# Decoder layer on eight cores: layer norm split into raw turn, mean product and row of roots, and large loads issued later

**Profiler page.** How to read it: one execution, slowest core, us unless ns; L and a number is a source line. 1 busy time by engine, 2 the same in 40 slices (tenths; PEclk the granted TensorE clock), 3 DMA queues, 4 the chain that set the end, 5 groups by cost and what they waited for, 6 DMA issues and landing times.

```text
span 48.2 us, 1064 instructions; the slowest of 8 cores (47.4 to 48.2 us)
## 1 busy us (share of the span) xinstructions
PE 42.6 (88%) x387; PEld 36.8 (76%) x387; DVE 25.8 (54%) x84; ACT 25.7 (53%) x88; POOL 7.0 (15%) x25
## 2 busy tenths in 40 slices
PE   1997999999999887996999999999999999999300
PEld 1885979549955766785887789999999999999200
DVE  0008523499980243597880412892698994276520
ACT  0661347389968330009864941199999967620000
POOL 5651960000000040000000031019200000000000
PEclk9999999999999999999999999999999999999997
DMA  0499599999999999998960000000000000000001
GB/s 0 61 342 222 181 270 316 300 337 265 306 357 337 320 326 337 347 340 261 272 172 29 0 0 0 7 7 0 0 0 0 0 0 0 0 14 0 0 0 54
DMA packets 1733, 6.96 MB, mean 144 GB/s; under 512 B 320, under 2 KB 832, under 8 KB 1344
## 3 DMA queue, kind: packets, MB, share of 16 engines
q1 hardware_dynamic: 1440, 6.43, 44.9%
q10 hardware_dynamic: 288, 0.46, 2.7%
HBM read 6.83 MB, written 0.07 MB: 143 GB/s over the span
## 4 chain that ended last, share of the span: by engine, by line
PE 72%; DVE 8%; DMA 8%; issue 2%; ACT 2%; POOL 1%; DVEq 0%; POOLq 0%
PE even L512 17%; PE odd L525 17%; DMA key_in<-key_pack 8%; PE even L375 4%; PE even L467 4%; PE odd L387 3%; DVE nmax L716 3%; PE even L459 3%; PE odd L473 2%; ACT cprobs L603 2%; PE odd L331 2%; PE odd L459 1%; PE even L439 1%; PE even L357 1%; PE odd L316 1%
## 5 line engine op out<-in xcount | busy, mean ns | idle before, releaser
L525 PE MATMUL odd<-expert_in,hid 128*128 128x128 f32 x72 | 9.1, 276 | 0.0
L525 PEld LDWEIGHTS odd<-expert_in,hid 128*128 128x128 f32 x72 | 8.6, 192 | 0.0
L639 ACT ACTIVATE hid<-even,ffn_in 128x128 f32<-128x128 f32 x24 | 6.5, 377 | 1.1 <-PE even L512 1.1
L512 PE MATMUL even<-x3T,expert_in 128*128 128x128 f32 x48 | 6.4, 277 | 0.0
L512 PEld LDWEIGHTS even<-x3T,expert_in 128*128 128x128 f32 x48 | 5.8, 192 | 0.0
L316 PE MATMUL odd<-zeros 128*128 128x128 bf16 x41 | 4.8, 279 | 1.0 <-DVE zeros L654 1.0
L271 POOL TENSOR_TENSOR rstd<-var_eps,minus_half 128x1 f32<-128x1 f32 x4 | 2.2, 549 | 22.3 <-ACT squares L556 20.9
L316 PEld LDWEIGHTS odd<-zeros 128*128 128x128 bf16 x41 | 4.0, 131 | 1.2 <-DVE zeros L654 1.0
L639 ACT ACTIVATE hid<-pre,ffn_in 128x128 f32<-128x128 f32 x12 | 3.6, 387 | 1.1 <-DVE pre L759 1.1
L795 DVE SCALAR_TENSOR_TENSOR acc<-odd,mix,acc 128x128 f32<-128x128 f32 x8 | 2.8, 350 | 2.1 <-PE odd L525 2.0
L603 ACT ACTIVATE cprobs<-even,shift 128x512 f32<-128x512 f32 x2 | 1.4, 682 | 4.1 <-DVE shift L724 4.1
(11 more groups left out here) (185 smaller groups left out, 77.9 us busy)
## 6 DMA issues: line engine op xcount, KB each, us to landing
expert_in<-expert_w SPq DMA_DIRECT2D x3, 1536.0 KB, 16.0
down_b_in<-down_b SPq DMA_DIRECT2D x1, 576.0 KB, 21.4
crows<-ctx_rows SPq DMA_DIRECT2D x1, 416.0 KB, 6.7
cT<-ctxT SPq DMA_DIRECT2D x1, 400.5 KB, 5.7
cross_in<-cross_pack ACTq DMA_DIRECT2D x1, 257.5 KB, 3.9
key_in<-key_pack ACTq DMA_DIRECT2D x1, 194.0 KB, 3.9
x_in<-x_pack SPq DMA_DIRECT2D x1, 128.0 KB, 3.0
wv_in<-w_v SPq DMA_DIRECT2D x1, 64.0 KB, 3.6
```

Source lines behind the costliest of these rows:

```text
L512: last = mm(up_bank[e % 4][:, i * P:(i + 1) * P], up_in(e, i), x3cT[:] if e < UNSCALED else x3T[:], start=True, stop=True)
L525: last = mm(b, hid[:, e % 4, i, :], down_in(e, i), start=(i == 0), stop=(e < E and i == IT - 1))
L639: a.activation(hid[:, e % 4, i, :], pre[:, e, i, :] if e < UNSCALED else up_bank[e % 4][:, i * P:(i + 1) * P], ACT.Gelu, bias=ff("up_b")[: ...
```

**Starting point.**

| what | before |
|---|---|
| median of 3 runs | 49.74 us (49.71 to 49.9) |
| the profiled execution's own time | 49.98 us |
| its span on the slowest core | 48.2 us |
| PE / VectorE / ScalarE / GpSimd busy | 42.6 / 25.8 / 25.7 / 7.0 us |
| x pack, issue to landing | 3.0 us |
| key pack, issue to landing | 3.9 us |
| cross pack, issue to landing | 3.9 us |
| cT / crows, issue to landing | 5.7 / 6.7 us |

**Reference program.**

```python
def _layernorm(x, axis=-1, eps=1e-05):
    m = jnp.mean(x, axis=axis, keepdims=True)
    v = jnp.var(x, axis=axis, keepdims=True)
    return (x - m) / jnp.sqrt(v + eps)

qkv = (x @ w_qkv).reshape(B, T, 3, H, hd)          # x here is _layernorm(x)
scores = jnp.einsum('bhqd,bhkd->bhqk', q, k) * scale
scores = jnp.where(causal[None, None], scores, -jnp.inf)
q_proj = jnp.einsum('bhtd,hd->bht', q[..., :3], dirs)
k_proj = jnp.einsum('bhtd,hd->bht', k[..., :3], dirs)
scores = scores + head_scales[None, :, None, None] * (q_proj[..., :, None] * k_proj[..., None, :])
attn = jax.nn.softmax(scores, axis=-1)
out = jnp.einsum('bhqk,bhkd->bqhd', attn, v).reshape(B, T, C)
return out @ w_out

x = x + attn(_layernorm(x)); x = x + xattn(_layernorm(x), ctx); x = x + ffn(_layernorm(x))
```

**Change tried.** x is turned raw by a product with the identity, and a second product, of the broadcast mean with minus the identity, is added to the same bank. q and k are computed from the centred tiles and multiplied by the roots, which are turned into rows; v takes the root as its scale. The head mask on q becomes two copies of wq with cleared halves and a product for each. SyncE waits for x and the key pack before it issues the context and all that follows, and ScalarE issues the cross pack behind its mask copy.

```diff
@@ -49,10 +49,10 @@
 MASKED = -1.0e30
 UNSCALED = 3
 
-FILL_START, FILL_LOAD, FILL_OWN, FILL_OTHER, FILL_RAW, FILL_ROW, FILL_QX, FILL_EXP, FILL_COPY = 10, 12, 4, 3, 6, 6, 6, 8, 2
+FILL_START, FILL_LOAD, FILL_MEAN, FILL_RAW, FILL_ROW, FILL_QX, FILL_EXP, FILL_COPY = 10, 8, 3, 6, 6, 6, 8, 2
 
 X_PACK = [("x_own", C), ("x_other", C)]
-KEY_PACK = [("wkT", C), ("dirs", C), ("hs", 1), ("seen", 1), ("head_mask", 2), ("wq", C)]
+KEY_PACK = [("wkT", C), ("dirs", C), ("hs", 1), ("seen", 1), ("wq", C)]
 CROSS_PACK = [("woutT", C), ("wqT", C), ("wkT2", P), ("bk", 1), ("bq", 1), ("wvT2", P), ("bv", 1)]
 FFN_PACK = [("gate_w", E), ("gate_b", E), ("up_b", EX * IT)]
 
@@ -127,8 +127,10 @@
 
         bn, mean_var = sb("bn", [P, 2, 6]), sb("mean_var", [P, 2, 2])
         var_eps, rstd = sb("var_eps", [P, 4]), sb("rstd", [P, 4])
-        xc_other = sb("xc_other", [P, C])
-        xn, xnT = sb("xn", [P, 2, C]), sb("xnT", [P, T])
+
+        minus, xcT, roots = sb("minus", [P, P]), sb("xcT", [P, T]), sb("roots", [P, T])
+
+        wq2 = sb("wq2", [P, 2, GROUPS, 2, D])
         x0 = sb("x0", [P, W])
         squares, residual = sb("squares", [P, V]), sb("residual", [P, C])
 
@@ -239,6 +243,9 @@
         def _(sp):
             sp.dma_start(x_in[:], x_pack).then_inc(x_loaded, 16)
             sp.dma_start(wv_in[:], w_v).then_inc(wv_loaded, 16)
+
+            sp.wait_ge(x_loaded, 16)
+            sp.wait_ge(key_loaded, 16)
             sp.dma_start(cT[:], ctxT).then_inc(cT_loaded, 16)
             sp.dma_start(crows[:].rearrange("p j d -> p (j d)"), ctx_rows).then_inc(crows_loaded, 16)
             sp.dma_start(ffn_in[:], ffn_pack).then_inc(ffn_loaded, 16)
@@ -282,11 +289,14 @@
             link(g.memset(ident[:], 0.0))
             diagonal(ident[:], ALU.not_equal, 1.0).then_inc(ident_ready, 1)
             pool.wait_ge(ident_ready, 1)
+            link(g.memset(minus[:], 0.0))
+            diagonal(minus[:], ALU.not_equal, -1.0).then_inc(minus_ready, 1)
             link(g.memset(minus_half[:], -0.5))
+            g.memset(wq2[:], 0.0).then_inc(wq_cleared, 1)
+            rstd_of(0)
+            rstd_of(1)
             g.memset(v[:], 0.0).then_inc(v_cleared, 1)
             pool.wait_ge(v_cleared, 1)
-            rstd_of(0)
-            rstd_of(1)
             g.tensor_copy(x0[:, 0:1], mean_var[:, 0, 0:1]).then_inc(x0_ready, 1)
             link(g.memset(centre[:], -1.0 / C))
             link(diagonal(centre[:, 1:V], ALU.not_equal, 1.0 - 1.0 / C))
@@ -327,28 +337,46 @@
 
 
             pe.wait_ge(ident_ready, 1)
+            pe.wait_ge(x_loaded, 16)
+            mm(bank(6)[:, 0:P], xf("x_own"), ident[:], start=True, stop=False)
+            mm(bank(5)[:, 0:P], xf("x_other"), ident[:], start=True, stop=False)
             pe.wait_ge(key_loaded, 16)
             mm(bank(4)[:, 0:C], kf("wkT"), ident[:], start=True, stop=False)
+            pe.wait_ge(minus_ready, 1)
+            pe.wait_ge(mean_ready, 1)
+            mm(bank(6)[:, 0:P], mean_var[:, 0, 0:1].to_broadcast([P, P]), minus[:], start=False, stop=True
+               ).then_inc(own_turned, 1)
             pe.wait_ge(geo_ready, 1)
             mm(bank(4)[:, 0:C], kf("wkT"), geo[:], start=False, stop=True).then_inc(wkg_filled, 1)
+            fill(FILL_MEAN, 7)
+            pe.wait_ge(mean_ready, 2)
+            mm(bank(5)[:, 0:P], mean_var[:, 1, 0:1].to_broadcast([P, P]), minus[:], start=False, stop=True
+               ).then_inc(other_turned, 1)
             pe.wait_ge(seen_ready, 2)
             for b in range(4):
                 mm(bank(b)[:, P:T], identb[:], masks[:, P:T], start=False, stop=False)
-            fill(FILL_OWN, 7)
-            pe.wait_ge(own_normed, 1)
-            tr(bank(6)[:, 0:P], xn[:, 0, :], ident[:]).then_inc(xn_turned, 1)
-            fill(FILL_OTHER, 7)
-            pe.wait_ge(other_normed, 1)
-            tr(bank(5)[:, 0:P], xn[:, 1, :], ident[:]).then_inc(xn_turned, 1)
+
+            def turn_root(t):
+                pe.wait_ge(rstd_ready, t + 1)
+                tr(bank(7)[:, t * P:(t + 1) * P], rstd[:, t:t + 1].to_broadcast([P, P]), ident[:]).then_inc(roots_filled, 1)
+
+            turn_root(0)
             pe.wait_ge(own_ready, 1)
-            mm(bank(6)[:, 0:P], kf("wq"), xnT[:, 0:P], start=True, stop=True).then_inc(q_filled, 1)
+            pe.wait_ge(wq_ready, 1)
+            for j in range(2):
+                last = mm(bank(6)[:, j * P:(j + 1) * P], wq2[:, j].rearrange("p g a d -> p (g a d)"), xcT[:, 0:P],
+                          start=True, stop=True)
+            last.then_inc(q_filled, 1)
             pe.wait_ge(wkg_ready, 1)
-            mm(bank(4)[:, 0:P], wkg[:], xnT[:, 0:P], start=True, stop=True).then_inc(k_filled, 1)
+            mm(bank(4)[:, 0:P], wkg[:], xcT[:, 0:P], start=True, stop=True).then_inc(k_filled, 1)
             pe.wait_ge(other_ready, 1)
-            mm(bank(5)[:, 0:P], wkg[:], xnT[:, P:T], start=True, stop=True).then_inc(k_filled, 1)
+            mm(bank(5)[:, 0:P], wkg[:], xcT[:, P:T], start=True, stop=True).then_inc(k_filled, 1)
+            pe.wait_ge(roots_ready, 1)
+            turn_root(1)
             pe.wait_ge(wv_loaded, 16)
-            mm(bank(7)[:, 0:C], xnT[:, 0:P], wv_in[:], start=True, stop=True)
-            mm(bank(7)[:, C:2 * C], xnT[:, P:T], wv_in[:], start=True, stop=True).then_inc(v_filled, 1)
+            pe.wait_ge(roots_ready, 2)
+            mm(bank(7)[:, 0:C], xcT[:, 0:P], wv_in[:], start=True, stop=True)
+            mm(bank(7)[:, C:2 * C], xcT[:, P:T], wv_in[:], start=True, stop=True).then_inc(v_filled, 1)
 
 
             def score_head(n):
@@ -360,7 +388,6 @@
             pe.wait_ge(k_ready, 2)
             for n in range(GROUPS):
                 score_head(n)
-            pe.wait_ge(q_ready, 2)
             for b in (4, 5, 6):
                 mask(b)
             pe.wait_ge(v_ready, 1)
@@ -557,27 +584,32 @@
                              ).then_inc(var_ready, 1)
 
             act.dma_start(key_in[:], key_pack).then_inc(key_loaded, 16)
-            act.dma_start(cross_in[:], cross_pack).then_inc(cross_loaded, 16)
             act.wait_ge(causal_ready, 1)
             copy(masks[:, 0:P], causal[:, 0:P]).then_inc(seen_ready, 1)
             act.wait_ge(key_loaded, 16)
             copy(geo[:], kf("dirs"), scale=kf("hs")).then_inc(geo_ready, 1)
             copy(masks[:, P:T], kf("seen").to_broadcast([P, P])).then_inc(seen_ready, 1)
+            act.dma_start(cross_in[:], cross_pack).then_inc(cross_loaded, 16)
+            act.wait_ge(wq_cleared, 1)
+            weights = kf("wq").rearrange("p (g a d) -> p g a d", a=2, d=D)
+            for j in range(2):
+                last = copy(wq2[:, j, :, j, :], weights[:, :, j, :])
+            last.then_inc(wq_ready, 1)
+            act.wait_ge(own_turned, 1)
+            copy(xcT[:, 0:P], bank(6)[:, 0:P]).then_inc(own_ready, 1)
             act.wait_ge(wkg_filled, 1)
             copy(wkg[:], bank(4)[:, 0:C], scale=1.0 / math.sqrt(D)).then_inc(wkg_ready, 1)
-            act.wait_ge(centred, 1)
-            act.wait_ge(rstd_ready, 2)
-            copy(xn[:, 1, :], xc_other[:], scale=rstd[:, 1:2]).then_inc(other_normed, 1)
-            act.wait_ge(xn_turned, 2)
-            copy(xnT[:, P:T], bank(5)[:, 0:P]).then_inc(other_ready, 1)
-            act.wait_ge(q_filled, 1)
-            for j in range(2):
-                copy(q[:, j, :], bank(6)[:, 0:P], scale=kf("head_mask")[:, j:j + 1]).then_inc(q_ready, 1)
+            act.wait_ge(other_turned, 1)
+            copy(xcT[:, P:T], bank(5)[:, 0:P]).then_inc(other_ready, 1)
+            for t in range(2):
+                act.wait_ge(roots_filled, t + 1)
+                copy(roots[:, t * P:(t + 1) * P], bank(7)[:, t * P:(t + 1) * P]).then_inc(roots_ready, 1)
             act.wait_ge(v_cleared, 1)
             act.wait_ge(v_filled, 1)
+            act.wait_ge(rstd_ready, 2)
             for t in range(2):
                 last = copy(v[:, t, :, 0:3:2, :], bank(7)[:, t * C:(t + 1) * C].rearrange(
-                    "p (g j d) -> p g j d", j=2, d=D))
+                    "p (g j d) -> p g j d", j=2, d=D), scale=rstd[:, t:t + 1])
             last.then_inc(v_ready, 1)
 
             for n in range(H):
@@ -657,18 +689,19 @@
             tokens = (xf("x_own"), xf("x_other"))
             for t in range(2):
                 link(d.bn_stats(bn[:, t, :], tokens[t]))
-                link(d.bn_aggr(mean_var[:, t, :], bn[:, t, :]))
+                d.bn_aggr(mean_var[:, t, :], bn[:, t, :]).then_inc(mean_ready, 1)
+                dve.wait_ge(mean_ready, t + 1)
                 d.tensor_scalar(var_eps[:, t:t + 1], mean_var[:, t, 1:2], EPS, None, ALU.add).then_inc(var_ready, 1)
-            d.tensor_scalar(xc_other[:], tokens[1], mean_var[:, 1, 0:1], None, ALU.subtract).then_inc(centred, 1)
-            dve.wait_ge(rstd_ready, 1)
-            d.tensor_scalar(xn[:, 0, :], tokens[0], mean_var[:, 0, 0:1], rstd[:, 0:1], ALU.subtract, ALU.mult
-                            ).then_inc(own_normed, 1)
```

(21 more changed lines are left out.)

**Estimate beforehand.** ScalarE was expected to bound the stage before the first score, which would start at about 8.2 us against 8.69: 0.45 us earlier, 0.3 of it the key pack's landing. Forecast 49.3 us, range 48.9 to 49.85.

**Outcome.** Slower: a run takes 1.4% more time than it did.

The changed kernel takes 50.53 us (median of 4 runs) where the kernel before takes 49.82 us: a ratio of 1.0136, 95% interval 1.0097 to 1.0175. It is slower by 0.7 us; 49.3 us was forecast, with faster at 0.62. The ratios compare runs in the fast state and leave out one run of the changed kernel (55.37 us) and, in the series behind the experiments, 7 of 39 runs of the kernel before (50.93 to 51.38 us), in six of which one core alone was 1.1 to 1.5 us longer than the next, a pattern of which no trace was kept.

The account below looks back on a forecast made before the run.

Parts of the forecast that it names:

- Loads: Before the first score: with cross, cT and crows held back, the key pack lands at about 4.3 us, worth 0.3 us.
- The two normalisations taken away: Ahead of the turns of x: both normalisations lie on the chain through xn to the first score and are removed.
- ScalarE bounds the stage: Before the first score: ScalarE makes nearly all copies; wq ends at 5.75, own x 6.05, wkg 6.3, other x 6.6 us.
- One product costs 0.22 us: On PE before the first score: the price given for one product, where the q product becomes twofold.
- The roots: Before the scores: first root copied by 6.9 us, second turned only after that (0.33 us) and copied by 7.55 us.
- Scores that start later end later: After the first score: PE and ScalarE run on as before, so what the scores gain reaches the end nearly whole.
- the held context and expert loads: Loads shifted by about 3 us: context wanted at 19 us, experts from 28 us, so they should cost nothing.
- The way to the other side: Cross pack, issued near 5 us, takes 6.7 us, lands at 11.7; PE stands 0.8 us: 50.1 us. Slower overall: chance 0.12.

**Why the prediction was wrong.**

The change was forecast to make the kernel 0.45 us faster and made it 0.7 us slower (50.53 against 49.82 us, ratio 1.0136). The main cause is the new layer norm. Alone, with the loads issued as before, it takes 52.11 us, 4.5% over the kernel before. It puts more of TensorE's f32 products ahead of the first score, most of them at the lower clock level on the slowest core, and it hangs the second root and the v products on a copy of ScalarE. The loads alone are a gain: 49.59 us, ratio 0.9952. They hide part of the loss. On the slowest core of the profiled executions the first product on loaded data started 0.78 us earlier (3.94 against 4.72), and from there to the first score the new form took 1.42 us longer (5.39 against 3.97).

- **Loads: the direction was right, the size too small, and the stage behind them ate it up.** The prediction had the key pack land at about 4.3 us instead of 4.59 and counted 0.3 us for it. It landed at about 3.8, and the first product on loaded data started 0.78 us earlier, which takes the 8 products of zeros instead of 12 ahead of it too. The forecast was wrong in spite of a larger gain here than it counted.
- **The two normalisations taken away: the prediction put them on the chain, and on the slowest core they were not.** The trace of the kernel before has, on its slowest core, the own tile's normalisation on VectorE and TensorE's pieces around the turn of that tile (L339):

```profile
5.17 0.34 DVE L664 TENSOR_SCALAR xn<-x_in,mean_var,rstd 128x128 f32<-128x128 f32 x1
...
6.34 0.43 PE odd L316 x4
6.77 0.14 PE odd L339
```

  The tile was ready at 5.51 us and TensorE came to it at 6.77, straight from products of zeros and without a wait. Only on three of the eight cores, where the clock had risen early, did it wait for a normalised tile, for 0.16 to 0.27 us at a time. So taking the normalisations away freed no wait on that core, while every product put in their place lengthened a queue that had no gap up to that point.
- **"ScalarE bounds the stage": this is the step that failed.** The sum was a row of ScalarE copies, own x at 6.05, wkg 6.3, the other x 6.6. On the slowest core they ended at 6.07, 6.50 and 7.17 us, and ScalarE had stood idle 1.10 and 0.39 us before the two copies of x, waiting for the mean products. That the first one fits is luck: the copies of wq ahead of it ended at 4.70 us and not at 5.75, and the wait made up the difference. TensorE's queue was the bound, and the sum didn't add it up: two products that turn x, two for the key weights and two for the means, at mostly 0.43 us a pair, with three zero products and the masks among them. On that core the two turns of x took 0.96 us (a transposition of a tile had taken 0.14 before) and the two mean products 0.78. Taking away the two mean products alone gave back 0.57 us (49.96 us, ratio 1.0019).
- **"One product costs 0.22 us": right for the higher clock level only.** The trace before already showed 0.43 us for the key pair at 5.49 us and 0.22 from about 7 us on. The products were priced by the later rows and moved into the earlier stretch. On core 2, where the clock rose by 4.3 us, the stage up to the q product took 2.02 us from 3.94; on core 7, where it rose at about 6.6, it took 3.25. The kernel before has a similar scatter of the clock, but its stage from the first product on loaded data to the first score took 3.74 to 4.06 us on all eight cores, while the new one took 4.28 to 5.53. In the timelines the slowest core came to its first score 0.57 us later than before (9.26 against 8.69), the fastest only 0.13 (8.04 against 7.91).
- **The roots: the wait was foreseen and its place mistaken.** The prediction had the second root copied by 7.55 us, right behind the first. In TensorE's program its turn stands behind the q and both k products, so it came at 8.08 and its copy ended at 8.51. The v products started after that and took 0.68 us instead of 0.44. From q to the first score 2.14 us went by instead of 1.41. With both roots turned ahead of q the kernel took 50.06 us (ratio 1.0032), 0.47 less.
- **Scores that start later end later: right.** From the first score to the end both kernels need 39.4 to 39.5 us, and the held context and expert loads cost nothing.
- **The way to the other side: another one came.** The cross pack was to land at 11.7 us and cost 0.8. It landed at about 9.2 us on the slowest core and cost nothing there. The way is real nevertheless: with the roots early and the means left out, on one core of the profiled execution it took 6.73 us, landed at 10.89 and held TensorE for 0.6 us. That the pack takes longer because it is issued later isn't shown: over the 8 cores it took 3.9 to 6.6 us in the kernel before and 4.0 to 6.6 in the changed one. The Trainium skill, page "DMA: Bandwidth & Descriptors", section "Queues, rings and completion order", says that an engine takes turns between the queues that have work, a packet at a time; no run here shows whether that sets the pack's time.

With the mean products gone and the roots early the new form takes 49.59 us, ratio 0.9978, and the old layer norm with the moved loads also takes 49.59, ratio 0.9952. They belong to different series, so the ratios count; these differ by 0.0026 and their intervals overlap. So the two items account for the loss within the noise, though this kernel leaves the mean out, and what remains of the new form, q as two products among it, shows no gain over the old. The turns of x as products were not tested by themselves.

What stays open: why the clock rises by 4.3 us on one core and at about 6.6 on another that runs the same program on data landed at the same moment. No run set it with all else held. How much of the changed kernel's loss is the clock and how much the number of products was therefore not separated by a run. The difference of 1.23 us between two cores prices the clock; the 0.57 us of the mean products contain both. The shortest stage of the changed kernel (4.28 us) is longer than the longest of the kernel before (4.06), so the clock alone is not the whole of it.

**What to carry to other kernels.**

Before a stage is moved onto TensorE to shorten a chain, add up everything in TensorE's own program ahead of the first consumer, in program order, and price each product by rows of the same stretch, not by rows from later on; here the first microseconds were twice as dear (0.43 against 0.22 us). Check in the trace before that the consumer really waits for the work that is taken away. Moving arithmetic off VectorE and ScalarE gained nothing here, where these engines had idle time and TensorE had none. A turn or a copy that frees others should stand in the queue at the moment its input is ready, ahead of products that could wait.

**What the runs showed of the hardware.**

The lower clock level isn't visible in the granted clock of the profile. Here is TensorE in core 7 of the changed kernel, in a stretch where an f32 pair takes 0.43 us and one where it takes 0.22 (us, busy, PEclk, DMA share, GB/s):

```profile
3.94:6.18 2.24, 2.24 (x13) 1.00 0.43 99
6.85:8.21 1.36, 1.34 (x15) 1.00 0.99 253
```

Both read 1.00. The spacing tells it: eight bf16 products of 128 columns in 0.85 us are 0.107 us each, one column a cycle at 1.2 GHz, and three in 0.17 us are 0.055 us each, 2.4 GHz. The Trainium skill, page "TensorE: Matmul & The Clock Gate", section "What's actually happening", says that the throttled clock is the default and activity releases it. The trace agrees in that every core starts at the lower level and rises while TensorE works.

A short stand of TensorE in this phase may cost more than itself. With the new layer norm alone, on two cores where x landed late and TensorE stood for 0.62 and 0.66 us, products stayed at the lower level until about 8.5 us, while on a third that stood for 0.58 us the clock rose at about 4.8. The same kernel with four more products of zeros over that gap had a ratio of 1.0246 instead of 1.0453, about 1.0 us less, though they compute nothing. That the filled gap is the reason is likely and not shown, since x landed earlier in the one execution of it that was profiled.
